# Fewer small VectorE operations in the routing, and six of eight shared-FFN groups behind the experts

### What is the reference?

```python
k_exp = jnp.exp(k * scale) + 1e-06
k_norm = jnp.cumsum(k_exp, axis=0)
qs = jax.nn.softmax(q * scale, axis=-1) / k_norm
...
scores = jax.nn.softmax(xf @ Wg, axis=-1)
weights, indices = jax.lax.top_k(scores, TOP_K)       # TOP_K = 4, E = 32
...
C = CAP_FACTOR * P // E
y = jnp.zeros_like(xf)
for e in range(E):
    pos = jnp.nonzero(pair_expert == e, size=C, fill_value=P)[0]
    ...
    out = swiglu(xg, W1[e], W2[e], W3[e]) * w[:, None]
    y = y.at[tok].add(out)
z = swiglu(xf, Ws1, Ws2, Ws3)                          # silu(x @ w1) * (x @ w3) @ w2
...
x = x + gb * (y + z)
```

### What was edited?

In the tile steps the key exponential's 1e-6 is added by a ScalarE activation, no longer by VectorE. The region's offset is not added to every expert's rank; the slot number is formed at the end for the four choices, and written as an integer directly. The token number is kept in the row tile itself and counted up there. The scatter waits for the weights too.

EARLY goes from 4 to 2 (groups of the shared FFN ahead of the experts), so six groups run in the tail, with two sets of buffers and with `shared_down` of a group between the halves of the next group's `shared_up`. The gate of the batch is multiplied into the shared FFN's last weights by GpSimd, four times 128x256 at one step of the tile pipeline, and VectorE adds the product from PSUM to x in one operation. The count of blocks is rounded arithmetically, and is worked out before the first group's output. The sum of a token's four rows is made of two adds of contiguous operands.

```diff
+        ws2_gated = sb("ws2_gated", [P, B, KD, D])
...
-        EARLY = GROUPS // B
+        EARLY = 2
...
-                    ge_all(gp, (s["slot_i_d"], t4.n + 1))
+                    ge_all(gp, (s["slot_i_d"], t4.n + 1), (s["weight_d"], t4.n + 1))
                     scatter_rows(t4, range(2))
-            over_tiles(gp, step)
+            def gate_weights():
+
+                gp.wait_ge(s["shared_in"], 48)
+                gp.wait_ge(s["modrow_done"], B)
+                gp.wait_ge(s["gate_steps"], 4 * B)
+                for b in range(B):
+                    for j in range(KD):
+                        gp.tensor_tensor(ws2_gated[:, b, j, :], ws2_sb[:, j, :], modrow[:, b, 3, :], ALU.mult)\
+                            .then_inc(s["ws2_gated_d"], 1)
+            over_tiles(gp, step, {TB + 1: gate_weights})
...
+            pe.wait_ge(s["slot_of_d"], NT)
             pe.matmul(ps[:, X_BANK, 320:320 + E], ones_bf[:, :], taken_sum[:, :], start=True, stop=True)\
                 .then_inc(s["count_mm"], 1)
 
             for g in range(1, EARLY):
                 shared_up(g, g % 2, g // 2 + 1, 0)
+                pe.wait_ge(s["ws2_gated_d"], 2 * B)
                 shared_down(g - 1)
...
                 shared_up(g, g % 2, g // 2 + 1, 1)
...
-            with pe.Fori(EARLY // 2, GROUPS // 2) as i:
-                regs = {}
-                for p in range(2):
-                    g, turn = Count(pe, i, 2, p, regs), Count(pe, i, 1, 1, regs)
-                    shared_up(g, p, turn, 0, late)
-                    shared_up(g, p, turn, 1, late)
-                    shared_down(g, late, 4)
+            for g in range(EARLY, GROUPS):
+                shared_up(g, g % 2, g // 2 + 1, 0, late[g % 2])
+                if g > EARLY:
+                    shared_down(g - 1, late[(g - 1) % 2], 4)
+                shared_up(g, g % 2, g // 2 + 1, 1, late[g % 2])
+            shared_down(GROUPS - 1, late[(GROUPS - 1) % 2], 4)
...
+                    ge_all(act, (s["kx_d"], t1.n + 1))
+                    act.activation(k_exp[:, t1.p, :], k_raw[:, :], ACT.Identity, bias=k_least[:, :]).then_inc(s["k_exp_d"], 1)
...
-                    dve.tensor_scalar(k_exp[:, t1.p, :], k_raw[:, :], 1e-6, None, ALU.add).then_inc(s["k_exp_d"], 1)
...
-                    dve.tensor_tensor(slot_no[:, :], ps[:, X_BANK, 320:320 + E], region_of[:, :], ALU.add)\
-                        .then_inc(s["slot_no_d"], 1)
...
-                    ge(dve, s["token_d"], t4.n)
-                    dve.tensor_copy(row[:, t4.p, META:META + 1], token4[:, :]).then_inc(s["meta_d"], 1)
+                    dve.scalar_tensor_tensor(out=slot_i[:, t4.p, :], in0=row[:, t4.p, EXPERT:EXPERT + TOPK], scalar=float(REGION),
+                                             in1=slot[:, :], op0=ALU.mult, op1=ALU.add).then_inc(s["slot_i_d"], 1)
...
-                    dve.tensor_copy(slot_i[:, t4.p, :], slot[:, :]).then_inc(s["slot_i_d"], 1)
...
-                    dve.tensor_tensor(z_gated[:, t % 2, :], ps[:, 4 + t % banks, 0:D], modrow[:, b, 3, :], ALU.mult)\
-                        .then_inc(s["z_gated_d"], 1)
-                    ge(dve, s["z_gated_d"], n + 1)
-                    dve.tensor_tensor(x_of(n), x_of(n), z_gated[:, t % 2, :], ALU.add).then_inc(s["x2_d"], 1)
+                    dve.tensor_tensor(x_of(n), x_of(n), ps[:, 4 + t % banks, 0:D], ALU.add).then_inc(s["x2_d"], 1)
...
             shared_act(0, [1])
-            shared_out(0, 0)
+            blocks_of_experts()
+            shared_out(0)
             shared_act(1, [0])
-            blocks_of_experts()
+            experts_of_blocks()
+            rows_of_blocks()
             shared_act(1, [1])
-            experts_of_blocks()
-            shared_out(1, 0)
-            for g, part in ((2, rows_of_blocks), (3, table_out)):
-                shared_act(g)
-                part()
-                shared_out(g, 0)
+            table_out()
+            shared_out(1)
...
-                dve.tensor_reduce(y_sum[:, t, :], pr[:, t, :, :].rearrange("p k d -> p d k"), AX.X, ALU.add).then_inc(s["y_sum_d"], 1)
...
+                    dve.tensor_tensor(y_half[:, t % 2, :, :], pr[:, t, 0:2, :], pr[:, t, 2:4, :], ALU.add).then_inc(s["y_half_d"], 1)
...
+                    dve.tensor_tensor(y_sum[:, t, :], y_half[:, t % 2, 0, :], y_half[:, t % 2, 1, :], ALU.add)\
+                        .then_inc(s["y_sum_d"], 1)
+
+            for k in range(GROUPS):
+                g = k + EARLY
+                sums_of_choices(k, 0)
+                if g < GROUPS:
+                    shared_act(g, [0], late[g % 2], 1)
+                sums_of_choices(k, 1)
+                if EARLY < g <= GROUPS:
+                    shared_out(g - 1, 4)
+                if g < GROUPS:
+                    shared_act(g, [1], late[g % 2], 1)
```

More of the change, by code:

```diff
@@ L45 @@
 NOWHERE = 1 << 20
+WHOLE = float(1 << 23)
 EPS = 1e-5
@@ L252, in adaln_kernel @@
         e_top = sb("e_top", [P, TOPK]); chosen = sb("chosen", [P, TOPK, E]); taken = sb("taken", [P, E], BF16)
[L253 to L256, removed]
+        taken_sum = sb("taken_sum", [P, E], BF16)
+        slot_of = sb("slot_of", [P, TOPK, E]); slot = sb("slot", [P, TOPK])
+        kept = sb("kept", [P, TOPK]); e_rec = sb("e_rec", [P, 1]); slot_i = sb("slot_i", [P, 2, TOPK], I32)
         phase(5248)
         count = sb("count", [P, E]); tail = sb("tail", [P, E]); tail_i = sb("tail_i", [P, E], I32)
-        more = view(E, NT); blocks = sb("blocks", [P, E]); blocks_upto = sb("blocks_upto", [P, E])
+        near = view(E); rounded = view(E); blocks = sb("blocks", [P, E]); blocks_upto = sb("blocks_upto", [P, E])
         past = sb("past", [P, 2, E]); past_blocks = sb("past_blocks", [P, 2, E])
@@ L292, in weights_view @@
             return next_part(w13_area, w13_end, dims)
-        pr = weights_view(4, TOPK, D); y_sum = weights_view(4, D); y_gated = weights_view(2, D)
+        pr = weights_view(4, TOPK, D); y_half = weights_view(2, 2, D); y_sum = weights_view(4, D); y_gated = weights_view(2, D)
         out_t = weights_view(4, D)
-        late = (h2g_late, weights_view(KD, 4 * P), weights_view(KD, 4 * P))
+        gate_late = weights_view(KD, 4 * P)
+        late = [(h2g_late, gate_late, weights_view(KD, 4 * P)) for _ in range(2)]
         ps = ctx.enter_context(nc.psum_tensor("ps", [P, 8, 512], F32))
@@ L307, in adaln_kernel @@
             ln2_stats_d ln2_mv_d ln2_var_d ln2_rstd_d h2_mid_d h2_d h2T_mm h2T_d logit_mm logits_d top_d top_at_d
[L308 to L311, removed]
+            top_neg_d e_all_d e_top_d idx_d chosen_d taken_d rank_mm taken_sum_d slot_of_d slot_d kept_d
+            e_rec_d weight_d slot_i_d
+            count_mm table_steps rounded_d tail_i_d wide_d table_mm table_d
+            g_mm u_mm gate_s_d act_s_d z_mm ws2_gated_d x2_d
             xbT_mm xbT_d up_mm gate_d actb_d actT_mm actT_d down_mm yb_d wt_d nthc_d dest_d
-            y_sum_d y_gated_d out_d""".split()
+            y_half_d y_sum_d y_gated_d out_d""".split()
         s = {n: sem(n) for n in names}
@@ L460, in load_pairs @@
             def load_pairs(n, t):
-                ge(sp, s["y_sum_d"], n - 3)
+                ge(sp, s["y_half_d"], n - 3)
                 sp.dma_start(pr[:, t, :, :].rearrange("p k d -> p (k d)"), pairs_of[ds(P * n, P), :]).then_inc(pr_in[t], 16)
@@ L483, in _ @@
             made = 0
-            for t, v in ((ident, 0.0), (before_bf, 1.0), (own_head, 1.0), (no_row, 0.0), (ident_bf, 0.0), (later_bf, 0.0)):
+            for t, v in ((ident, 0.0), (before_bf, 1.0), (own_head, 1.0), (no_row, 0.0), (row, 0.0), (ident_bf, 0.0), (later_bf, 0.0)):
                 gp.memset(t[:], v).then_inc(s["const_a"], 1)
@@ L489, in _ @@
             gp.memset(minus_half[:, :], -0.5)
+            gp.memset(k_least[:, :], 1e-6)
             gp.memset(v_pad[:], 0.0)
@@ L496, in _ @@
             gp.iota(choice_no[:, :], [[1, TOPK]], base=0, channel_multiplier=0, allow_small_or_imprecise_dtypes=True)
-            gp.iota(block_starts[:, :, :], [[0, E], [P, NT]], base=0, channel_multiplier=0, allow_small_or_imprecise_dtypes=True)
             gp.iota(block_no[:, :], [[P, 2]], base=0, channel_multiplier=1, allow_small_or_imprecise_dtypes=True)
-            gp.iota(token4[:, :], [[0, 1]], base=0, channel_multiplier=TOPK, allow_small_or_imprecise_dtypes=True)
             gp.wait_ge(s["const_a"], made)
+            for p in range(2):
+                gp.iota(row[:, p, META:META + 1], [[0, 1]], base=(p - 2) * TOPK * P, channel_multiplier=TOPK,
+                        allow_small_or_imprecise_dtypes=True)
             gp.affine_select(out=ident[:, :], in_=ident[:, :], compare_op=ALU.not_equal, fill=1.0, base=0,
@@ L643, in shared_down @@
             def shared_down(g, part=early, banks=2):
-                act = part[2]
+                act, b = part[2], g // (GROUPS // B)
                 ge(pe, s["act_s_d"], 2 * g + 2)
                 for t in range(4):
-                    ge(pe, s["z_gated_d"], 4 * g + (t - banks + 1))
```

(83 more changed lines are left out.)

10 lines of the change are left out of this document (1 added, 9 removed).

### What did one profiled run look like?

One profiled execution on the slowest core, in us unless ns is written; L12 is line 12 of the kernel. 1 busy time (PEld: TensorE's weight loads), 2 busy tenths in 40 slices (PEclk: granted clock), 3 DMA queues, 4 the chain that ended last, 5 costly groups with the idle time before them and its releaser, 6 DMA issues.

```text
span 782.5 us, 19327 instructions
## 1 busy us (share of the span) xinstructions
PE 676.3 (86%) x4501; PEld 499.2 (64%) x4502; DVE 594.8 (76%) x2556; ACT 391.6 (50%) x1016; POOL 387.5 (50%) x464
## 2 busy tenths in 40 slices
PE   6788888988889888887898999999999999995660
PEld 4455655665556666555456888888888888853330
DVE  2986999999999999998576565656565556549996
ACT  2353555565555555555411666666666666620000
POOL 3014345454445544454541566666666566645554
PEclk9997999999999999999999999999999999997875
DMA  8996111111111111113363554454545455349884
GB/s 291 308 304 218 50 57 70 70 63 64 61 62 72 67 61 63 57 70 125 105 209 118 172 160 152 154 157 156 159 157 159 142 163 160 115 158 305 264 265 136
DMA packets 73826, 111.52 MB, mean 143 GB/s; under 512 B 11446, under 2 KB 56379, under 8 KB 73792
## 3 DMA queue, kind: packets, MB, share of 16 engines
q1 hardware_dynamic: 58144, 73.20, 30.8%
q0 software_dynamic: 14592, 36.87, 12.7%
q10 hardware_dynamic: 1056, 1.05, 0.4%
HBM read 63.47 MB, written 51.78 MB: 147 GB/s over the span
## 4 chain that ended last, share of the span: by engine, by line
PE 68%; ACT 9%; DVE 8%; issue 8%; DMA 3%; POOL 2%; SPq 0%; DVEq 0%; POOLq 0%; ACTq 0%
PE ps L768 17%; PE ps L790 9%; PE ps L664 6%; ACT work L814 4%; PE ps L783 4%; PE ps L615 4%; PE ps L626 4%; PE ps L639 4%; DVE w L1225 4%; PE ps L659 4%; PE ps L609 3%; PE ps L672 3%; ACT work L850 3%; PE ps L777 2%; PE ps L729 2%
## 5 line engine op out<-in xcount | busy, mean ns | idle before, releaser
L548 POOL DMA_INDIRECT pair_rows<-work,dest x160 | 157.4, 984 | 123.1 <-issue 95.3
L519 POOL DMA_INDIRECT slots<-row,slot_i x128 | 127.5, 996 | 112.7 <-DVE slot_i L1097 86.2
L768 PE MATMUL ps<-w,work 128*128 x640 | 164.8, 380 | 0.9 <-ACT work L887 0.5
L768 PEld LDWEIGHTS ps<-w,work 128*128 128x128 f32 x640 | 120.9, 190 | 19.0 <-issue 2.9
L1213 DVE COPY work<-ps 128x128 f32<-128x128 f32 x160 | 46.7, 292 | 75.5 <-PE ps L777 73.4
L814 ACT ACTIVATE work<-ps 128x1024 f32<-128x1024 f32 x64 | 65.9, 1032 | 61.6 <-PE ps L615 61.6
L790 PE MATMUL ps<-w2e,work 128*128 x320 | 95.8, 381 | 0.7 <-DVE work L1213 0.5
L894 ACT ACTIVATE work<-ps,wt 128x256 f32<-128x256 f32 x160 | 75.9, 474 | 14.5 <-PE ps L790 2.2
L884 ACT ACTIVATE work<-ps 128x128 f32<-128x128 f32 x160 | 44.4, 278 | 62.6 <-PE ps L768 62.6
L887 ACT COPY work<-ps 128x256 f32<-128x256 f32 x160 | 59.6, 372 | 16.5 <-PE ps L783 8.7
L664 PE MATMUL ps<-wT,work 128*128 128x512 f32 x128 | 62.8, 614 | 1.5 <-DVE work L1107 1.5
(11 more groups left out here) (179 smaller groups left out, 1378.0 us busy)
## 6 DMA issues: line engine op xcount, KB each, us to landing
work<-slots SPq DMA_DIRECT2D x160, 136.0 KB
w<-pair_rows SPq DMA_DIRECT2D x32, 512.0 KB, 4.6
w2e<-in_L_ffn_W_dram SPq DMA_DIRECT2D x1, 4096.0 KB, 24.0
h2T_dram<-work SPq DMA_DIRECT2D x32, 128.0 KB
out_dram<-w SPq DMA_DIRECT2D x32, 128.0 KB, 3.8
x_all<-in_L_attn_x_dram SPq DMA_DIRECT2D x3, 1280.0 KB, 13.0
work<-h2T_dram SPq DMA_DIRECT2D x6, 512.0 KB, 4.5
pair_rows<-work,dest POOLq DMA_INDIRECT x160
```

The lines of the kernel that those rows point to most:

```text
L519: gp.indirect_dma_start(slots, bass.IndirectOffsetOnAxis(ap=slot_i[:, tile.p, k:k + 1], axis=0), row[:, tile.p, :], None).then_inc(scatter ...
L548: gp.indirect_dma_start(pair_rows, bass.IndirectOffsetOnAxis(ap=dest[:, q, :], axis=0), yb[:, q % 4, :], None, bounds_check=N * TOPK - 1, ...
L768: mm = pe.matmul(ps[:, 2 + q % 2, 0:2 * HE], xbT[:, q, j, :], w13[:, ds(e, 1), j, :].rearrange("p o n -> p (o n)"), start=(j == 0), stop=( ...
```

### How fast was the old version?

| what | value |
|---|---|
| median of 3 runs | 783.67 us (782.0 to 785.77) |
| profiled execution | 784.13 us, its span 782.5 us |
| mean granted TensorE clock | 0.964 |
| PE, DVE, ACT, POOL busy | 676.3, 594.8, 391.6, 387.5 us |
| tile steps in full flow, 240 to 360 us | PE busy 104.83 of 120 us, DVE 113.00, ACT 67.00 |
| tail, 700 to 720 us | PE 11.19 of 20 us, DVE 19.86, POOL 11.61, clock 0.81, 316 GB/s |

### What was expected?

It took TensorE and ScalarE to bound the tile steps, TensorE then the clearing to bound the experts' begin, and VectorE, TensorE and transfers to lie close in the tail: 783.7 - 15.5 - 8 = 760 us, 748 to 772 in 8 of 10 cases.

### Did it help?

Faster: a run takes 1.2% less time than it did.

| | before | changed |
|---|---|---|
| median | 784.15 us (782.0 to 785.77, 4 runs) | 775.92 us (771.62 to 776.15, 4 runs) |
| ratio | 1 | 0.9884, 95% interval 0.9842 to 0.9926 |
| profiled span | 782.5 us | 774.3 us |
| granted clock, mean | 0.964 | 0.962 |
| DVE busy | 594.8 us | 544.3 us |

The kernel is 8.2 us faster by the medians; the ratio is of the means, 774.9 and 784.0 us. The last four lines of the table are read from the two traces. (The experts' first link is the second block's transposition; TensorE had begun the first block 1.1 us before it in both.) They divide the result: the tile steps end 5.3 us later, the way from there to the experts is 13.7 us shorter, the experts take 2.7 us longer (268.5 for 265.8), and the tail is 2.4 us shorter.

A forecast was written before the change was run, and what follows sets the result against it.

The forecast's parts named there:

- Tile steps, counted as zero: Tile steps: TensorE and ScalarE form the chain, so VectorE's relief returns 0 to 3 us; GpSimd's multiplies may cost 1 or 2.
- Between tiles and experts, 15.5 us earlier: Between tiles and experts: two groups fewer give 20.6 us, but clearing 32 tails then comes last; experts begin 15.5 us earlier.
- The experts, no term in the sum: The experts' own stretch, after their begin and before the tail: the prediction's sum gave it no change.
- The tail, 8 us shorter: From experts' end to kernel's end: 91 us should become some 83, with three engines within 15 us of one another.
- three separate bounds: Tail: VectorE 64 us and some 6 of waits; TensorE 62 us, then 13 of sums; transfers 73 us for 23.1 MB.
- The adds' prices: Tail, VectorE: two contiguous adds for a token's four rows, about 0.95 and 0.5 us, in place of a 1.91 us sum.
- The way to the slower side: Tail: TensorE at the lower clock throughout, six groups take 124 us, kernel about 819 us; slower had chance 0.02.

### Why was the prediction right in direction and wrong in size?

The prediction gave 760 us, 748 to 772, and the kernel took 775.9: faster, as foreseen with 0.96, but by 8 us and not by 24. Two steps failed by nearly the same amount: the tail, which was to be 8 us shorter and was 2.4 (5.6 us missing), and the tile steps, which were put at nothing and ended 5.3 us late. Two smaller terms make up the rest: 1.8 us between tiles and experts, and 2.7 us in the experts.

**The main cause.** The 8.2 us are the two shared-FFN groups that left the stretch ahead of the experts, 20.6 us of TensorE's work. With four groups ahead of the experts again, and all the rest of the change kept, the kernel took 784.18 us, 1.0001 times the kernel before (0.9968 to 1.0035). Moving the two groups brought the end of the experts forward by 10.3 us and made the tail 2.3 us longer. The rest did not pay on balance: what it lost in the tile steps it gave back in the tail. Of its parts, the two adds in place of the reduction saved VectorE 16.6 us in the tail, and putting the reduction back cost no more than can be told (777.9 us, ratio 0.9894 for 0.9884).

**Tile steps, counted as zero.** This step failed. That VectorE's smaller load would return nothing, since the chain runs through TensorE and ScalarE, was right: VectorE's busy time fell from 113.0 to 107.0 of 120 us, and the step stayed at 10.7 us. That GpSimd's four multiplications might hold up one step by 1 or 2 us was the right mechanism, too small and then left out of the sum: the steps ran 2.5 us late after them, and with the four spread over four steps the kernel took 771.15 us, 4 to 5 us less. The wait itself, 1.4 us of TensorE, was within the forecast; the rest of the cost is the lower clock that followed it. A further 2.8 us went at the end of the tile steps. There TensorE stood 3.51 us for a row tile that a scatter's landing releases, for 2.67 before the change, and the clock stood at 0.52 from 375 to 385 us, for 1.00; half a group's eight matmuls took 4.42 us, for 3.52. No run was made that isolates what let it fall here: all seven traced kernels with the change have the wait of 3.51 us and a lower clock behind it, and the kernel before has 2.67 us and kept 1.00. Together the last rank came 5.3 us late.

**Between tiles and experts, 15.5 us earlier.** The way from the last rank of the routing to the experts became shorter by 13.7 us (38.5 to 24.8), near the forecast; the 5.3 us of the line above turn that into 8.4. The reason for 13.7 and not 20.6 was the forecast one: TensorE is done, and the clearing of the row tails, which ran in the groups' shadow before, comes last. The last clearing was issued at 409.1 us for 412.9 before, since GpSimd still scatters until 399 us; TensorE waited 7.4 us for the first block. A share of 24 tails for SyncE and 8 for GpSimd, in place of 16 each, made the kernel slower by about 5 us by the ratios, so GpSimd's issues alone do not set it; whether at 16 each the issues or the bytes do (the DMA engines were 98% busy from 400 to 410 us) stays open.

**The experts, no term in the sum.** They took 268.5 us for 265.8. After its wait of 7.4 us TensorE ran the first blocks at a clock of 0.59 (410 to 420 us), and most of the 2.7 us went there: of the lead of 8.4 us at the experts' begin 6.1 were left after the fourth block and 5.7 at their end. With four groups ahead of the experts, where TensorE came straight from its own work, they took 265.6 us.

**The tail, 8 us shorter.** This step failed too: from the end of the experts to the end of the kernel it was 91.3 us and is 88.9. The prediction worked out three separate bounds, VectorE's 64 us and 6 of waits, TensorE's 62 and 13, the transfers' 73, and put 83 us, 8 more than the longest, with no term that says for what. In this kernel the three hang on one another, and that cost 14 us over the longest. The chain of the tail (shares by line, then start, length, what):

```profile
by line: PE ps L650 41.5%; PE ps L660 20.1%; DMA w<-pair_rows 10.2%; issue 7.5%; POOL w L567 4.9%; DMA pair_rows<-work,dest 2.5%; POOL w L571 2.3%; DVE w L1227 1.9%; DVE w L1222 1.7%; DVE w L1113 0.9%; ACT w L830 0.7%; SPq L467 0.5%; SPq L4
...
689.76 4.48 DMA w<-pair_rows
...
695.54 0.69 DVE w L1113
...
696.37 6.47 PE ps L650 x8
...
706.29 6.87 PE ps L650 x16
```

In the changed kernel VectorE stands at the first pair load before it makes the product that TensorE needs; before the change both products of a group came ahead of its sums. TensorE waited 4.1 us, and then needed 6.47 us at the lower clock for the eight matmuls that take 3.44 us at the full one (half of 6.87). With one more wait of 0.8 us its six groups took 70.1 us for the 62 counted, to 755.6 us. Then 18.7 us followed, where 13 us of sums had been counted: after the last activation product, at 751.1 us, VectorE had still to sum eight tiles, and each load waited behind a store, which waited for GpSimd.

With both products of the first group made ahead of the sums the kernel took 773.79 us, and a round of load, sum, gate, add and store became the chain. With two of each token's four rows left out of the loads as well it took 772.1 us, and TensorE was the chain again. By the ratios (0.9884, 0.9845, 0.9797) the first step gave 3 us, inside the intervals, and both together 7 us. By the length of the tail in the traces (88.9, 88.2 and 85.9 us) they gave 0.7 and 3.0 us, and the first of these is within what kernels with one and the same tail show (87.8 to 88.9). So the limits lie a few us from one another, and taking one away gives no more than its distance to the next.

**The adds' prices** were 877 and 530 ns, with 0.95 and 0.5 us estimated: within 8%.

**The way to the slower side,** TensorE at the lower clock all through the tail, did not come: from 700 to 760 us it was granted 0.95 to 1.00.

### What carries over to other kernels?

Work moved out of one stretch is worth only the distance to what runs in its shadow there, so price the second chain, here the clearing, on its own. In the stretch that receives the work, do not take the longest of the separate bounds: follow one product through the in-order queues, and ask what each engine stands at when the next needs it. A few microseconds of helper work in one step of a full pipeline can be spread over several steps at no cost in work, and here that gave half as much as the whole change did. And a wait of TensorE can cost more than its own length: count the slower matmuls behind it.

### What did the runs show of the hardware?

Two VectorE adds whose operands both lie in SBUF slowed GpSimd's multiplications and adds beside them: 840 and 832 ns a tile for 726 and 725 with the reduction before, and 727 again when the reduction was put back. The adds themselves ranged from 679 to 1,253 ns (median 770), and in the run with halved loads, where both engines were less often idle, they took 925 ns on average. The page SBUF — State Buffer of the Trainium skill, section Who interferes with whom, states that a VectorE instruction with two SBUF inputs contends with a GpSimd one that reads SBUF, and that a reduction does not; these rows agree.

Waits of TensorE cost more than their length in three places of the traces of the changed kernel, because the granted clock was lower behind them. In the tile steps a wait of 1.4 us for a row was followed by a clock of 0.66 over 5 us; with GpSimd's multiplications spread the wait was gone and the clock stayed at 1.00. At the end of the tile steps TensorE stood 3.51 us and had 0.52 from 375 to 385 us; the kernel before stood 2.67 us and kept 1.00. Ahead of the experts it stood 7.4 us and had 0.59 from 410 to 420 us. One and the same wait does not always cost the same: the step of the four multiplications cost 2.6 us in two traces and 4.3 us in four. The four runs of the changed kernel lay from 771.62 us at a mean granted clock of 0.970 to 775.9 and 776.15 us at 0.962 to 0.964.
